# Sorting the nodes of a graph: another order of the lists, nine steps to a squeeze, and a step of three operations

**Trace summary.** One profiled execution on the slowest core, in us unless ns is written; L12 is line 12 of the kernel. 1 busy time (PEld: TensorE's weight loads), 2 busy tenths in 40 slices (PEclk: granted clock), 3 DMA queues, 4 the chain that ended last, 5 costly groups with the idle time before them and its releaser, 6 DMA issues. The chain is left out here.

```text
span 3871.2 us, 61949 instructions
## 1 busy us (share of the span) xinstructions
PE 3036.6 (78%) x21791; PEld 2846.5 (74%) x21791; DVE 2802.9 (72%) x6339; ACT 1705.9 (44%) x3458; POOL 2281.0 (59%) x2214
## 2 busy tenths in 40 slices
PE   0003789899999993999999999967998898647673
PEld 0002677788888883999999999967988897646663
DVE  8963888888888885888988898745655565445442
ACT  0003355567777763555555555433434343212221
POOL 0244775445555514577777777367737772777772
PEclk9997899999999996999999999988999898878886
DMA  0002122123222223344444444357656674555551
GB/s 11 4 3 42 34 78 76 65 72 104 93 99 96 92 73 113 132 158 160 163 153 154 161 160 160 122 169 191 229 175 200 199 228 152 172 146 176 169 181 62
DMA packets 187345, 486.72 MB, mean 126 GB/s; under 512 B 65321, under 2 KB 70494, under 8 KB 187018
## 3 DMA queue, kind: packets, MB, share of 16 engines
q0 software_dynamic: 97152, 217.09, 19.5%
q1 hardware_dynamic: 89866, 265.43, 19.2%
HBM read 258.54 MB, written 228.26 MB: 126 GB/s over the span
## 5 line engine op out<-in xcount | busy, mean ns | idle before, releaser
L1880 POOL DMA_INDIRECT link_rows<-h_rows,row_at x672 | 720.3, 1072 | 320.0 <-issue 217.4
L1968 ACT ACTIVATE link_mean<-link_sm,inv_deg 128x256 f32<-128x256 f32 x480 | 204.9, 497 | 717.9 <-DVE link_sm L2006 717.9
L1675 DVE TENSOR_TENSOR lone_hT_lo<-lone_h,lone_hT_hi 128x512 fp32r<-128x512 f32 x464 | 314.7, 679 | 108.6 <-ACT lone_hT_hi L1584 108.6
L1525 PE MATMUL lone_z<-w_hi_s,lone_hT_lo 128*128 128x256 f32 x1392 | 392.9, 282 | 0.0
L1523 PE MATMUL lone_z<-w_hi_s,lone_hT_hi 128*128 128x256 f32 x1392 | 392.7, 282 | 0.0
L1524 PE MATMUL lone_z<-w_lo_s,lone_hT_hi 128*128 128x256 f32 x1392 | 392.6, 282 | 0.0
L2011 DVE TENSOR_TENSOR link_hT_lo<-link_h,link_hT_hi 128x512 fp32r<-128x512 f32 x240 | 165.4, 689 | 310.1 <-ACT link_hT_hi L1977 310.1
L1584 ACT CAST lone_hT_hi<-lone_h 128x512 fp32r<-128x512 f32 x464 | 264.1, 581 | 221.2 <-PE lone_h L1502 221.1
L1923 PE MATMUL link_a<-ident,link_mean 128*128 128x128 f32 x960 | 158.7, 292 | 252.4 <-ACT link_mean L1968 252.4
L860 POOL DMA_INDIRECT att_xo<-in_x,node x160 | 166.6, 1041 | 309.6 <-DVE att_x L1228 271.3
L1450 POOL DMA_INDIRECT out_x<-lone_x,node x232 | 230.1, 992 | 195.1 <-DVE lone_x L1701 142.0
(11 more groups left out here) (388 smaller groups left out, 10917.8 us busy)
## 6 DMA issues: line engine op xcount, KB each, us to landing
h_rows<-lone_rows SPq DMA_DIRECT2D x174, 512.0 KB, 3.2
link_hs<-h_rows SPq DMA_DIRECT2D x120, 512.0 KB, 4.9
h_rows<-link_res SPq DMA_DIRECT2D x80, 512.0 KB, 3.4
x_rows<-att_x SPq DMA_DIRECT2D x40, 512.0 KB, 2.9
h_rows<-att_ho SPq DMA_DIRECT2D x40, 512.0 KB, 4.4
link_xs<-x_rows SPq DMA_DIRECT2D x40, 512.0 KB, 5.3
link_rows<-h_rows,row_at POOLq DMA_INDIRECT x672
lone_x<-in_x,node POOLq DMA_INDIRECT x232
```

Of the source, the lines that this page charges most:

```text
L1525: ins = nc.tensor.matmul(region, hT_lo[s.u][j][:, mine], hi[:, c, :], start=False, stop=(t == 1 and c == C - 1))
L1675: V.tensor_tensor(hT_lo[s.u][j][:], ps_h[j][:, :], hT_hi[s.u][j][:].bitcast(F32), ALU.subtract).then_inc(lo_ready, 1)
L1880: G.indirect_dma_start(out=rows[s % RS][:, t, :], out_offset=None, in_=h_rows[q.k][:, :], in_offset=bass.IndirectOffsetOnAxis(ap=con["row_ ...
```

**Timings so far.**

| what | value |
|---|---|
| time, median of 3 runs | 3871.41 us (3869.13 to 3876.02) |
| the profiled execution's own time | 3872.78 us |
| its span | 3871.2 us |
| VectorE busy, 64.60 to 128.00 us | 58.38 of 63.40 us |
| VectorE busy, 168.00 to 220.00 us | 47.28 of 52.00 us |
| GpSimd busy, 168.00 to 220.00 us | 7.09 of 52.00 us |
| GpSimd busy, 220.00 to 270.00 us | 34.66 of 50.00 us |

**Computes.**

```python
# attention over the edges that end in a node
scores = jnp.einsum('ehd,ehd->eh', q[src], k[dst]) / jnp.sqrt(D)
e = jnp.exp(scores - jax.ops.segment_max(scores, dst, num_segments=N)[dst])
probs = e / jax.ops.segment_sum(e, dst, num_segments=N)[dst]
x = x + jax.ops.segment_sum(v[src] * probs[:, :, None], dst, num_segments=N).reshape(N, DIM) @ Wo.T + bo
# three layers
for i in range(3):
    agg = jax.ops.segment_sum(h[src], dst, num_segments=N) / deg
    z = norm_i(agg @ Wl[i] + b[i] + h @ Wr[i])
    h = (jax.nn.relu(z) if i != 2 else z) + h
```

**Modification.** Three things change. A step of the squeeze writes from one buffer into the other: the mask, then the words that stay, then a copy under the shifted mask of the words that move. The first squeeze and those of lists 0 and 1 have nine steps instead of ten, with three new tests that nine are enough. The places are computed and sent first, then the lists of several links (2, 3, 4), then lists 0 and 1; the tests stand before lists 0 and 1. The clears of the buffers between squeezes (`rest`, two memsets at the start and others) go.

```diff
-        ORDER = (0, 1, 2, 3, 4, 5)
+        ORDER = (5, 2, 3, 4, 0, 1)
...
-            V.memset(net[:], 0)
-            V.memset(hit[:], 0)
...
+            def origin(bits):
+                return hit if bits % 2 else net
             def squeeze(width, bits):
+                now, then_in = (hit, net) if bits % 2 else (net, hit)
                 for b in range(bits):
                     k = 1 << b
-                    then(V.tensor_scalar(bit[:, 0:width], net[:, 0:width], 31 - b, 31,
+                    then(V.tensor_scalar(bit[:, 0:width], now[:, 0:width], 31 - b, 31,
                                          ALU.logical_shift_left, ALU.arith_shift_right))
-                    then(V.tensor_tensor(hit[:, 0:width], bit[:, 0:width], net[:, 0:width], ALU.bitwise_and))
-                    then(V.tensor_tensor(net[:, 0:width], net[:, 0:width], hit[:, 0:width], ALU.bitwise_xor))
-                    then(V.tensor_tensor(net[:, 0:width], net[:, 0:width], hit[:, k:width + k], ALU.bitwise_or))
-            def rest(width):
-                then(V.memset(hit[:, width:NET], 0))
+                    then(V.scalar_tensor_tensor(out=then_in[:, 0:width], in0=bit[:, 0:width], scalar=-1, in1=now[:, 0:width],
+                                                op0=ALU.bitwise_xor, op1=ALU.bitwise_and))
+                    then(V.copy_predicated(then_in[:, 0:width - k], bit[:, k:width], now[:, k:width]))
+                    now, then_in = then_in, now
...
-            squeeze(WE, 10)
-            V.tensor_copy(node_w[:], net[:, 0:WN])
-            rest(WN)
+            squeeze(WE, BITS)                      # BITS = 9
+            then(V.tensor_copy(node_w[:], net[:, 0:WN]))
...
-            pack(0, ...); squeeze(WN + 32, 10); rest(WN); unpack(0, 384, 0); send(0)
-            pack(1, ...); attach(...); squeeze(WN + 32, 10); rest(WN); unpack(1, 224, 19); send(1)
-            (several links: squeeze(WN, 9); lists 2, 3, 4: squeeze of 8, 7, 7 steps, unpack, send)
-            (places from inc[k], has[k]; send(K))
+            (places from inc[k], has[k]; send(K))
+            (several links: squeeze(WN, 9); lists 2, 3, 4: squeeze of 8, 7, 7 steps, unpack, send)
...
+            V.tensor_scalar(bad[:, NB - 2:NB - 1], stop[:, K:K + 1], EC + GN - (1 << BITS) + 0.5, None, ALU.is_lt)
+            for j, k in ((3, 0), (4, 1)):
+                then(V.tensor_tensor(tail[:], stop[:, K:K + 1], stop[:, k:k + 1], ALU.subtract))
+                then(V.tensor_scalar(bad[:, NB - j:NB - j + 1], tail[:], (1 << BITS) - 32.5, None, ALU.is_gt))
...
             V.tensor_reduce(got[:], bad[:], AX.X, ALU.add).then_inc(sums_ready, 1)
+            pack(0, ...); squeeze(WN + 32, BITS); unpack(0, 384, 0); send(0)
+            pack(1, ...); attach(...); squeeze(WN + 32, BITS); unpack(1, 224, 19); send(1)
             dve.wait_ge(sums_up, 1)
             V.tensor_scalar(con["flag"][:], ps_row[0:1, 0:1], 0.5, None, ALU.is_lt)
```

More of the change, by code:

```diff
@@ L116, in place_nodes @@
     EC = pl.EC
-    WN, GN = 512, 32
-    NET = EC + GN + 512
+    WN, GN, BITS = 512, 32, 9
+    NET = EC + GN
     LISTS = ((0, 32, 12), (1, 32, 7), (2, 8, 8), (3, 1, 16), (4, 1, 8))
@@ L121, in place_nodes @@
     ROWG = ([g for _, g, _ in LISTS] + [GN])
-    NB = 5 + 2 * K
+    NB = 8 + 2 * K
     with ExitStack() as ctx:
@@ L143, in place_nodes @@
         inc_m, place = sb("inc_m", [P, WN]), sb("place", [P, WN])
+        multi_fl, multi_deg, multi_at = sb("multi_fl", [P, WN]), sb("multi_deg", [P, P]), sb("multi_at", [P, WN])
         count, base, total = sb("count", [P, K + 1]), sb("base", [P, K + 1]), sb("total", [P, K + 1])
@@ L354, in _ @@
                                         op0=ALU.mult, op1=ALU.add))
-            then(V.tensor_tensor(net[:, GN:WE], word[:], loop[:], ALU.mult))
-            squeeze(WE, 10)
-            V.tensor_copy(node_w[:], net[:, 0:WN])
-            rest(WN)
+            V.memset(origin(BITS)[:, 0:GN], 0)
+            then(V.tensor_tensor(origin(BITS)[:, GN:WE], word[:], loop[:], ALU.mult))
+            squeeze(WE, BITS)
+            then(V.tensor_copy(node_w[:], net[:, 0:WN]))
             then(V.tensor_scalar(field[:], node_w[:], 20, None, ALU.arith_shift_right))
@@ L404, in _, with pack @@
             then(V.tensor_scalar(dbase[:], dbase[:], -float(SKIP), None, ALU.add))
-            def pack(k, column, rank_in, mine, grow, w):
+            def pack(k, column, rank_in, mine, grow, w, into):
                 V.tensor_scalar(tmp[:, 0:w], rank_in, lead[:, k:k + 1], None, ALU.add)
@@ L412, in pack, with attach @@
                                             op0=ALU.mult, op1=ALU.add))
-                then(V.tensor_tensor(net[:, grow:grow + w], word[:, 0:w], mine, ALU.mult))
-            def attach(high, mine, grow, w, at_bit):
+                then(V.tensor_tensor(into[:, grow:grow + w], word[:, 0:w], mine, ALU.mult))
+            def attach(high, mine, grow, w, at_bit, into):
                 then(V.tensor_tensor(word[:, 0:w], high, mine, ALU.mult))
@@ L419, in attach @@
                 then(V.tensor_scalar(field[:, 0:w], field[:, 0:w], at_bit, None, ALU.logical_shift_left))
-                then(V.tensor_tensor(net[:, grow:grow + w], net[:, grow:grow + w], field[:, 0:w], ALU.bitwise_or))
+                then(V.tensor_tensor(into[:, grow:grow + w], into[:, grow:grow + w], field[:, 0:w], ALU.bitwise_or))
             def merge(k):
@@ L473, in send @@
                 merge(k)
[L475 to L522, removed]
             for k in range(K):
@@ L529, in _ @@
                 else:
-                    then(V.scalar_tensor_tensor(out=inc[k][:], in0=inc[k][:], scalar=word[:, 0:1], in1=has[k][:],
+                    then(V.scalar_tensor_tensor(out=tmp[:, 0:WN], in0=inc[k][:], scalar=word[:, 0:1], in1=has[k][:],
                                                 op0=ALU.add, op1=ALU.mult))
-                    then(V.tensor_tensor(place[:], place[:], inc[k][:], ALU.add))
+                    then(V.tensor_tensor(place[:], place[:], tmp[:, 0:WN], ALU.add))
             then(V.tensor_copy(item[K][:, :, 0], place[:]))
@@ L535, in _ @@
             V.tensor_copy(con["first_place"][:], place[:, 0:1])
+            then(V.tensor_scalar(word[:, 0:WN], col[:, 0:WN], 513.0, 1.0, ALU.mult, ALU.add))
+            then(V.tensor_tensor(word[:, 0:WN], word[:, 0:WN], inc_m[:], ALU.subtract))
+            then(V.tensor_tensor(origin(9)[:, 0:WN], word[:, 0:WN], multi[:], ALU.mult))
+            then(V.scalar_tensor_tensor(out=multi_fl[:], in0=deg[:], scalar=1024.0, in1=fl[:], op0=ALU.mult, op1=ALU.add))
+            attach(multi_fl[:], multi[:], 0, WN, 18, origin(9))
+            squeeze(WN, 9)
+            then(V.tensor_copy(multi_w[:], net[:, 0:P]))
+            M = slice(0, P)
+            then(V.tensor_scalar(field[:, M], multi_w[:], 18, None, ALU.logical_shift_right))
+            then(V.tensor_copy(multi_fl[:, M], field[:, M]))
+            then(V.tensor_scalar(field[:, M], multi_w[:], 28, None, ALU.logical_shift_right))
+            then(V.tensor_copy(multi_deg[:, M], field[:, M]))
+            then(V.tensor_scalar(field[:, M], multi_w[:], 14, 23, ALU.logical_shift_left, ALU.logical_shift_right))
+            then(V.tensor_copy(multi_at[:, M], field[:, M]))
+            V.tensor_scalar(multi_at[:, 128:256], multi_deg[:, M], 2.0, None, ALU.is_equal)
+            V.tensor_scalar(multi_at[:, 256:384], multi_deg[:, M], 3.0, None, ALU.is_equal)
+            then(V.tensor_scalar(multi_at[:, 384:512], multi_deg[:, M], 3.5, None, ALU.is_gt))
+            for j in range(3):
+                mine = multi_at[:, 128 + 128 * j:256 + 128 * j]
+                ins = V.tensor_tensor_scan(valid[:, 128 + 128 * j:256 + 128 * j], zero[:, M], mine, 0.0, ALU.add, ALU.add)
+            then(ins)
+            for j, k in enumerate((2, 3, 4)):
+                mine, grow, bits = multi_at[:, 128 + 128 * j:256 + 128 * j], 8 if k == 2 else 0, 8 if k == 2 else 7
+                then(V.memset(origin(bits)[:, 0:P + 8], 0))
+                pack(k, multi_at[:, M], valid[:, 128 + 128 * j:256 + 128 * j], mine, grow, P, origin(bits))
+                attach(multi_fl[:, M], mine, grow, P, 19, origin(bits))
+                squeeze(P + grow, bits)
+                unpack(k, ROWG[k] * chunks[k], 19)
+                send(k)
             for k in range(K + 1):
@@ L554, in _ @@
             V.tensor_reduce(got[:], bad[:], AX.X, ALU.add).then_inc(sums_ready, 1)
+            pack(0, col[:, 0:WN], inc[0][:], has[0][:], 32, WN, origin(BITS))
+            then(V.memset(origin(BITS)[:, 0:32], 0))
+            squeeze(WN + 32, BITS)
+            unpack(0, 384, 0)
+            send(0)
+            pack(1, col[:, 0:WN], inc[1][:], has[1][:], 32, WN, origin(BITS))
+            then(V.memset(origin(BITS)[:, 0:32], 0))
+            attach(fl[:], has[1][:], 32, WN, 19, origin(BITS))
+            squeeze(WN + 32, BITS)
+            unpack(1, 224, 19)
+            send(1)
             dve.wait_ge(sums_up, 1)
```

**Effect.** New time over old: 0.9846, so faster.

The changed kernel takes 3813.14 us (median of 4 runs, 3809.83 to 3815.62) against 3871.17 us for the kernel before (median of 4 runs, 3869.13 to 3876.02): 58.0 us less. The ratio of the two is 0.9846, with a 95% interval from 0.983 to 0.9861. The profiled execution has a span of 3809.4 us.

The account below looks back on a forecast made before the run. The sort, paced by VectorE, was taken as a serial stage; 48 us less VectorE work and a 10 us tail for 20.6 us end the issue near 229 us, 58 us earlier: 3813 us, range 3801 to 3831 us.

Parts of the forecast that it names:

- a serial stage in front of everything: Sort: no later stage runs until its lists are out, so what it gives up leaves the end almost one for one.
- VectorE paces it: Sort: VectorE sets the pace, finishing at 267.0 us; 48 us of its work was to go.
- The squeezes: Three operations a step, fewer wide steps: 10.5 us saved in the first, 9.6 in each wide list, 6.5 at 512.
- The 22 narrow steps: Narrow steps of the sort on VectorE: 0.33 us saved in each, 7 us in all.
- The shortening of the copies: Copies in the sort's new steps: each grows shorter with each step, an estimated 2.5 us together.
- The clears of the spare buffer between the squeezes: Sort on VectorE: clears of buffers that go, about 3 us in the trace.
- The tail behind VectorE: GpSimd's stores after VectorE's end: only seven of list 1, 9 us plus about 1, where 20.6 us stood.
- The open term: New squeeze step: no row has a copy under a mask; its price was taken at the two-input rate.
- The 35 us: Gain left, about 35 us, if the masked copy costs twice a two-input operation.
- The limit of three times: Masked copy at over three times the two-input price, some 2.2 us wide, eats the gain; slower kernel chance 0.03.

**Why the prediction held.**

The main cause is the shorter step of the squeeze, three VectorE operations for four. With the four operations and their clears put back, and all else as changed, the sort's last store goes out at 267.45 us instead of 227.38 us, and the kernel took 3858.21 us, only 17.8 us less than the kernel before on the same chip, where the whole change gives 58.0 us. Of the 59.2 us by which the whole change brings that store forward, from 286.60 us, 40.1 are this step (with the clears that it makes needless, about 4 us), 8.2 the nine steps for ten (measured with four operations), and 10.9 the new order (measured with the old squeeze). These three were put in one after the other, first the order, then nine steps, then the step, so they add up; taken off singly from the finished kernel the step, the nine steps and the order are worth 40.1, 4.4 and 13.7 us.

- **That the sort is a serial stage in front of everything, and that its gain reaches the end almost one for one, held.** In the kernel before, the changed one and four variants that undo one part or two of the change, VectorE began the next block 9.13 or 9.14 us after the start of the last store. From the first gather after it to the end there were 3540 to 3547 us in all six, in no order of speed.
- **That VectorE paces it held.** It gave up 47.8 us, from 267.0 to 219.2 us, where 48 were forecast. Had GpSimd's 67 stores paced the end, sending the first of them sooner would have brought most of the gain. But GpSimd idles 13.4 us before the last list, and the new order with the old squeeze, which sends its first store 24.7 us sooner, took 3864.32 us beside 3875.99 us for the kernel before on the same chip.
- **The squeezes.** The first one went from 30.26 to 19.52 us (10.7 us less), that of list 0 from 27.52 to 17.71 us (9.8), that of list 1 from 27.60 to 17.80 us (9.8), that for all nodes with several links (width 512) from 23.72 to 17.16 us (6.6). The forecast, with every copy at full width and the price of a two-input operation, was 10.5, 9.6, 9.6 and 6.5 us. The 22 narrow steps gave 7.7 us, where 7 were forecast.
- **The shortening of the copies was mis-sized.** That each step copies fewer words was put at 2.5 us beside those savings. All squeezes together gave about 1.4 us beyond them, 0.7 us of it in the four wide ones. The copies did get shorter: the nine of list 0 took 6.3 us, where nine of 762 ns make 6.9. But a copy under the mask is dearer than it was taken to be, 762 ns at 543 words where the two-input operation takes 725 ns at 544, and nine of the latter make 6.5 us.
- **The clears of the spare buffer between the squeezes were mis-sized the other way.** They were put at 3 us; with the waits around them they come to about 4. The two misses nearly cancel. The two clears at the start, 1.00 us each, gave nothing and were not counted: VectorE waits for the edges behind them, until 18.70 us before and 19.07 us after. The timeline of VectorE in the kernel before, 118 to 124 us, shows what a clear costs between squeezes: in list 0 there are 0.80 us between the end of the squeeze and the operation behind the clear, for a clear of 0.57 us.

```profile
119.52 0.72 DVE L343 TENSOR_TENSOR srt_net<-srt_net,srt_hit 128x544 int32<-128x544 int32 x1
120.44 0.57 DVE L347 MEMSET srt_hit<- 128x618 int32 x1 [0.20 <-DVE srt_net L343]
121.04 0.36 DVE L448 CAST srt_valid<-srt_net 128x384 f32<-128x384 int32 x1
```

- **The tail behind VectorE held.** Seven stores were forecast to leave about 10 us behind VectorE's end, where the old order left 20.6 us (267.0 to 287.57 us). They end 9.2 us behind it (219.2 to 228.35 us).
- **The open term was the price of a copy under a mask.** It was taken as that of a two-input operation, with 35 us of gain left at twice that and a slower kernel beyond three times. It came out 5% dearer. The 35 us were a slip: the copies of the changed kernel take 31.8 us in all, so at twice the price of a two-input operation somewhat under 30 us of the gain would have been left, an estimate from these rows. The limit of three times fits them.
- **That the forecast of 3813 us was met to within 1 us is in part luck.** Two terms missed by about 1 us each in opposite directions, and the runs of one kernel lie 6 to 7 us apart.

That an operation with one source tensor is cheaper by the word than one with two is what the mask and the other operations show: between widths 128 and 618 a two-input bit operation grows from 292 to 803 ns, 1.04 ns a word; the mask, one source and two shifts, grows from 230 ns at 136 to 483 ns at 618, 0.52 ns a word. The Trainium skill, page "VectorE: DVE Perf Modes", section "Mode 2×_2P — use both read ports for one tensor", states that a single-source operation on 32-bit words in SBUF gives two results a cycle by using both read ports for it, and that a two-tensor one cannot. The trace agrees with it in that ratio of two.

**What to carry to other kernels.**

In a chain of dependent VectorE operations count two-input passes over the data, not the work in them: here two bit operations with a constant fitted in one pass at the price of one (725 ns at 544 words), and a copy under a mask, laid over the words that stay, saved the clears and the merging operation. Where one engine computes lists and another sends them, compute last a list that needs few stores: here only the stores behind the last computed list stood in the path, seven of them (9.2 us) in the place of 20.6 us. Price such a reordering against the kernel as it will be: it was worth 10.9 us with the long squeeze and 13.7 us with the short one.

**What the runs showed of the hardware.**

A copy under a mask on 32-bit words costs about 1.1 ns a word on VectorE (480 ns at 288 words, 762 ns at 543), a little more than a two-input operation, and its price follows the words it is given, down to 0.28 us at 106. A scalar-tensor-tensor of two bit operations on int32 words costs the same as a plain two-input operation (803 ns against 803 ns at 618). From the start of the last indirect store to VectorE's first operation in the next block it is the same 9.13 to 9.14 us in six kernels, whether each partition stored 64 words (list 1) or 32 (the places).
